# Graph attention with residual norm on eight cores: the last unit's queues in a new order, unit 6's contexts one side group later

## Chip, cores and metric

The kernel runs on all 8 cores of one Trainium2 chip. Each core computes 16 of the 128 graphs and no core talks to another. The metric is the time of the slowest core in microseconds; lower is better. The kernel before takes 227.99 us, the median of 3 runs (227.7 to 228.71).

## Reference

```
h = x
for l in range(2):
    m_left, m_right = h @ W_left[l].T, h @ W_right[l].T
    u = (h @ m_left.T) / sqrt(384) on and above the diagonal, (h @ m_right.T) / sqrt(384) below it
    p = exp(u) * adj;  attention = p / (sum(p) + 1e-10)
    ctx = attention @ (h @ W_lin[l].T + b_lin[l])
    h = relu((ctx - mean) / (std(ddof=1) + 1e-3) * ln_a[l] + ln_b[l])
out = layernorm(x + h)
```

x is (128, 128, 384) in float32 and adj is (128, 128, 128) of zeros and ones.

## Kernel before

Each core takes its 16 graphs in four quads of four. A unit is one layer of one quad, and there are eight: unit 6 is layer 2 of the third quad, unit 7 (`LAST`) layer 2 of the last one. Every matrix product is made of three passes, because each operand is held as a high part (rounded to fp32r by ScalarE) and a low part (the rest, subtracted by VectorE or GpSimd). So each product of TensorE is followed by a copy on ScalarE and a subtraction on VectorE before it can be used.

In a unit, `sides` makes one bank of h @ W_side (unit 7 has twelve half banks, k = 0 to 11, each nine matmuls of 256 columns; the other units six banks of 512); `sides_high` copies it on ScalarE (L625) and `sides_low` subtracts on VectorE (L794). `linear` makes a graph's linear part (nine matmuls of 384 columns), `linear_sum` adds the bias on VectorE (L805), `linear_high` rounds it on ScalarE (L635), `linear_low` takes the rest on GpSimd (L1150; for the last two graphs VectorE does it, L811). `scores` needs the low parts of the sides. `select_scores`, `mask_scores`, `attention` and `attention_low` (L820, L828, L835, L843, VectorE) alternate with `exponentials` and `attention_high` (L644, L653, ScalarE) and make the softmax. `context` multiplies the attention with the linear part. Unit 6's contexts are copied to y by `take_context` (L665, ScalarE), and a context can start only when the one two before it is copied, since there are two banks.

After a unit's contexts comes its normalisation, which runs beside the next unit: `layer_stats` (L855), `layer_moments` (L861, L866), `deviation` (L1161, GpSimd), `layer_den`, `layer_scale`, `layer_bias` (L875, L882, L889), then y = relu(affine) plus the residual (`normalise` L693 on ScalarE, `scale_a` L1172 and `shift_b` L1177 on GpSimd, or `scale_a` and `affine` L911, L919 on VectorE; `add_residual` L933), the second norm's `output_stats`, `output_moments`, `output_variance`, `output_bias` (L941, L948, L955, L961) with `output_rstd` (L1167) on GpSimd, `output_norm` (L671) on ScalarE and a store by SyncE. The tail after unit 7 is the same for that unit, graph by graph, and ends with `end_norm` (L677, L967) and four stores. y has two buffers: unit 7 writes into the one of unit 5, so unit 7's first `normalise` waits until unit 5's store has landed.

There is no scheduler. The order of each engine's queue is that of the calls in its block, waits are semaphores, and each engine works its queue strictly in order. Units 0 to 6 come from loops, and unit 7 is written out by hand with unit 6's normalisation woven in (u = 7, v = 6). Side and linear banks share a ring of four PSUM banks, in the order of `RING_ORDER` and `RING_ORDER_LAST`; a bank is free again when its `sides_low` or `linear_sum` is done.

Of the kernel before, what the change touches and what calls it, by code (L numbers as in the profile page):

```python
# [26 lines left out]
QB = 4  # L27


def gnn_attention_resnorm_kernel(nc, x_nat, x0_t, x_t, adj_pair, w0_blocks, w1_side, w_lin_t, rows, cols, out):  # L30
# [6 lines left out]
    HC = H // P  # L37
    QS = QB * S
    NG = 2 * HC
# [62 lines left out]
    def groups(u):  # L102
# [4 lines left out]
    RING_ORDER_LAST = ([("g", k) for k in range(NG)] + [("l", 0), ("l", 1)] + [("g", k) for k in range(NG, NG + 4)]  # L107
                       + [("l", 2)] + [("g", k) for k in range(NG + 4, 2 * NG)] + [("l", 3)])
# [28 lines left out]
    with ctx:  # L137
# [292 lines left out]
        def _(pe):  # L430
# [132 lines left out]
            linear(LAST, 0)  # L563
            scores(LAST, 0)
            scores(LAST, 1)
            linear(LAST, 1)
            for k in range(NG, 2 * NG):
                sides(LAST, k)
                if k == NG + 1:
                    context(LAST, 0)  # L570
                if k == NG + 2:
                    context(LAST, 1)
                if k == NG + 3:
                    linear(LAST, 2)
            for b in (2, 3):
                scores(LAST, b, range(HC - 1))
            for b in (2, 3):
                scores(LAST, b, range(HC - 1, HC))
            linear(LAST, 3)
            context(LAST, 2)  # L580
            context(LAST, 3)

        @block.scalar
        def _(act):
# [146 lines left out]
            for b in context_after(LAST - 1, -1):  # L731
                take_context(LAST - 1, b)
            for k in range(NG):
                sides_high(LAST, k)
                if k < QB - 1:
                    output_norm(LAST - 2, [k + 1])
                for b in context_after(LAST - 1, k):
                    take_context(LAST - 1, b)
                if k == 3:
                    normalise(LAST - 1, 1)  # L740
            normalise(LAST - 1, 2)
            normalise(LAST - 1, 3)
            linear_high(LAST, 0)
            exponentials(LAST, 0)
            attention_high(LAST, 0)
            for k in range(NG, 2 * NG):
                sides_high(LAST, k)
# [549 lines left out]
```

## Time and profile before

| | |
|---|---|
| median of 3 runs | 227.99 us |
| the profiled execution | 227.42 us |
| its span, first to last instruction of the slowest core | 225.7 us |
| busy: TensorE, VectorE, ScalarE, GpSimd | 209.5, 163.3, 112.6, 110.8 us |
| cores | 225.1 to 225.7 us |

Busy shares are means over the whole span. The change concerns the last 43 us, in which unit 7 and the two tails lie. Starts are microseconds from the span's start. In a timeline row the number in brackets at the end is how long the engine sat idle before the row, and who ended that. Neighbouring instructions on VectorE and ScalarE overlap by some 0.1 us in the records, so the pace of a series is the distance of its starts, which is a little below its durations.

### The profile page before, as it was taken

The page shows a single profiled execution, that of the slowest core. Times are in us where ns is not written, and L with a number is a line of the kernel's source. Part 1 is how long each engine was busy: PE and PEld are TensorE (multiplying, and loading weights), DVE is VectorE, ACT ScalarE, POOL GpSimd, SP SyncE. Part 2 cuts the span into 40 slices and gives each one's busy share as a digit, 9 for nine tenths or more (in the row PEclk, how much of TensorE's full clock was granted, in tenths as well). Part 3 has the DMA queues.
Part 4 walks back from the last instruction along what each step waited for, and adds up shares of the span by engine and source line. Part 5 has one row for each costly group of instructions (what it writes and reads, how often), then busy time and mean ns, then how long its engine had stood idle before and what let it go on. Part 6 is the DMA issues. An engine that isn't in the chain of part 4 may idle for free.

```text
span 225.7 us, 3337 instructions; the slowest of 8 cores (225.1 to 225.7 us)
## 1 busy us (share of the span) xinstructions
PE 209.5 (93%) x1176; PEld 186.3 (83%) x1176; DVE 163.3 (72%) x365; ACT 112.6 (50%) x209; POOL 110.8 (49%) x115
## 2 busy tenths in 40 slices
PE   7899999999999999999999999999999988999700
PEld 2588998899889988899889978899889978989600
DVE  2566877379644885388779946488789967999794
ACT  4448625431539225623586138933586158442752
POOL 2006956461524513451369553461369434787682
PEclk9999999999999999999999999999999999999975
DMA  6998840200233002410331005600310181200042
GB/s 149 283 299 262 231 150 0 96 1 0 72 81 130 0 26 64 130 63 9 81 85 64 0 0 151 131 0 12 79 52 1 31 250 56 85 3 0 0 174 105
DMA packets 11248, 19.22 MB, mean 85 GB/s; under 512 B 1760, under 2 KB 8800, under 8 KB 11232
## 3 DMA queue, kind: packets, MB, share of 16 engines
q1 hardware_dynamic: 10944, 18.62, 28.3%
q10 hardware_dynamic: 288, 0.39, 0.7%
q8 instruction: 9, 0.15, 0.3%
q14 instruction: 7, 0.06, 0.1%
HBM read 12.72 MB, written 3.15 MB: 70 GB/s over the span
## 4 chain that ended last, share of the span: by engine, by line
PE 72%; DVE 14%; ACT 4%; issue 3%; DMA 3%; POOL 2%; POOLq 0%; SPq 0%; DVEq 0%; ACTq 0%
PE ps_r L434 16%; PE ps_r L433 16%; PE ps_r L432 16%; PE ps_u L432 4%; PE ps_u L434 4%; PE ps_u L433 4%; DMA h<-x_t 3%; PE ps_c L432 2%; PE ps_c L434 2%; PE ps_c L433 2%; DVE y L919 2%; PE ps_r L474 2%; PE ps_r L468 2%; PE ps_r L471 2%; DVE y L933 2%
## 5 line engine op out<-in xcount | busy, mean ns | idle before, releaser
L794 DVE TENSOR_TENSOR g_lo<-ps_r,g_hi 128x512 fp32r<-128x512 f32 (+1 forms) x54 | 33.5, 627 | 33.6 <-ACT g_hi L625 33.4
L1150 POOL TENSOR_TENSOR lin_lo<-lin,lin_hi 128x384 fp32r<-128x384 f32 x30 | 30.5, 1031 | 47.6 <-ACT lin_hi L635 47.6
L434 PE MATMUL ps_r<-h_hi,ws_lo 128*128 128x512 f32 (+1 forms) x144 | 52.6, 365 | 0.0
L433 PE MATMUL ps_r<-h_lo,ws_hi 128*128 128x512 f32 (+1 forms) x144 | 52.6, 365 | 0.0
L432 PE MATMUL ps_r<-h_hi,ws_hi 128*128 128x512 f32 (+1 forms) x144 | 52.4, 364 | 0.0
L625 ACT ACTIVATE g_hi<-ps_r 128x512 fp32r<-128x512 f32 (+1 forms) x54 | 29.3, 548 | 27.4 <-PE ps_r L434 21.7
L1145 POOL TENSOR_TENSOR h_lo<-h,h_hi 128x512 fp32r<-128x512 f32 x21 | 29.3, 1407 | 20.5 <-ACT h_hi L594 20.5
L635 ACT ACTIVATE lin_hi<-lin 128x384 fp32r<-128x384 f32 x31 | 15.5, 523 | 34.6 <-DVE lin L805 34.6
L434 PE MATMUL ps_r<-wl_hi,h_lo 128*128 128x384 f32 x96 | 32.3, 336 | 0.0
L433 PE MATMUL ps_r<-wl_lo,h_hi 128*128 128x384 f32 x96 | 32.3, 336 | 0.0
L432 PE MATMUL ps_r<-wl_hi,h_hi 128*128 128x384 f32 x96 | 32.3, 336 | 0.0
L434 PEld LDWEIGHTS ps_r<-h_hi,ws_lo 128*128 128x128 f32 x144 | 27.0, 188 | 4.5
L432 PEld LDWEIGHTS ps_r<-h_hi,ws_hi 128*128 128x128 f32 x144 | 27.1, 188 | 3.7
L433 PEld LDWEIGHTS ps_r<-h_lo,ws_hi 128*128 128x128 f32 x144 | 27.1, 188 | 3.6
L432 PE MATMUL ps_u<-g_hi,h_hi 128*128 128x256 f32 x96 | 26.9, 281 | 1.0 <-DVE g_lo L794 1.0
L433 PE MATMUL ps_u<-g_lo,h_hi 128*128 128x256 f32 x96 | 26.6, 278 | 0.0
L434 PE MATMUL ps_u<-g_hi,h_lo 128*128 128x256 f32 x96 | 26.6, 277 | 0.0
L432 PEld LDWEIGHTS ps_u<-g_hi,h_hi 128*128 128x128 f32 x96 | 18.1, 188 | 1.4 <-DVE g_lo L794 1.2
L432 PEld LDWEIGHTS ps_r<-wl_hi,h_hi 128*128 128x128 f32 x96 | 18.0, 188 | 0.1
L433 PEld LDWEIGHTS ps_r<-wl_lo,h_hi 128*128 128x128 f32 x96 | 18.0, 188 | 0.1
L433 PEld LDWEIGHTS ps_u<-g_lo,h_hi 128*128 128x128 f32 x96 | 18.0, 188 | 0.0
L434 PEld LDWEIGHTS ps_u<-g_hi,h_lo 128*128 128x128 f32 x96 | 18.0, 188 | 0.0
(98 smaller groups left out, 383.0 us busy)
## 6 DMA issues: line engine op xcount, KB each, us to landing
h<-z_t SPq DMA_DIRECT2D x64, 48.0 KB, 1.9
h<-x_t SPq DMA_DIRECT2D x3, 768.0 KB, 8.2
x_res<-x_nat SPq DMA_DIRECT2D x3, 768.0 KB, 5.9
out<-y SPq DMA_DIRECT2D x3, 768.0 KB, 4.1
y<-w_lin_t SPq DMA_DIRECT2D x2, 576.0 KB, 7.7
masks<-adj_pair SPq DMA_DIRECT2D x4, 256.0 KB, 3.3
adj_nat<-adj_pair SPq DMA_DIRECT2D x4, 256.0 KB, 3.8
h<-x_t SPq DMA_DIRECT2D x3, 256.0 KB, 6.0
```

The costliest lines, as they stand in the source:

```text
L432: pe.matmul(out_ap, a_hi, b_hi, start=first, stop=False)
L433: pe.matmul(out_ap, a_hi, b_lo, start=False, stop=False)
L434: return pe.matmul(out_ap, a_lo, b_hi, start=False, stop=last)
L468: pe.matmul(o, a_hi, b_hi, start=c == 0, stop=False)
L471: pe.matmul(o, a_lo, b_hi, start=False, stop=False)
L474: last = pe.matmul(o, a_hi, b_lo, start=False, stop=c == HC - 1)
L625: nc.scalar.activation(g_hi[:, m, bs.start:bs.stop, side * S:(side + 1) * S], group_bank(u, k, bs), ACT.Copy).then_inc(g_hi_done, 1)
L635: nc.scalar.activation(lin_hi[u % 2][:, b, 0:H], lin_sum(u, b), ACT.Copy).then_inc(lin_hi_done, 1)
L794: nc.vector.tensor_tensor(g_lo[at], group_bank(u, k, bs), g_hi[at].bitcast(fp32), ALU.subtract).then_inc(g_lo_done, 1)
L919: nc.vector.scalar_tensor_tensor(y[n][:, b, 0:H], y[n][:, b, 0:H], k_ln[n][:, b:b + 1], b_row, ALU.mult, ALU.add).then_inc(affine_done, 1)
L1145: nc.gpsimd.tensor_tensor(split_chunk(h_lo, u, c), h32_chunk(u, c), split_chunk(h_hi, u, c).bitcast(fp32), ALU.subtract).then_inc(h_lo_don ...
L1150: nc.gpsimd.tensor_tensor(lin_lo[u % 2][:, b, 0:H], lin32[:, b, :], lin_hi[u % 2][:, b, 0:H].bitcast(fp32), ALU.subtract).then_inc(lin_lo_ ...
```

## The change

`RING_ORDER_LAST` is written in another way, but its twelve side banks and four linear banks stand in the same order. On TensorE the four contexts of unit 6 move: before, two stood behind the first side group of unit 7 and one each behind the second and the third; now two stand behind the second and one each behind the third and the fourth. The rest of TensorE's order is the same. The queues of VectorE, ScalarE and GpSimd hold the same instructions for unit 7 as before, in a new order. SyncE's queue is the same, and so are units 0 to 6.

```diff
@@ tensor
-            for b in context_after(LAST - 1, -1):
-                context(LAST - 1, b)
-            for k in range(NG):
-                sides(LAST, k)
-                for b in context_after(LAST - 1, k):
-                    context(LAST - 1, b)
+            u, v = LAST, LAST - 1
+            sides(u, 0)
+            sides(u, 1)
+            context(v, 0)
+            context(v, 1)
+            sides(u, 2)
+            context(v, 2)
+            sides(u, 3)
+            context(v, 3)
...
@@ scalar
+            take_context(v, 0)
+            sides_high(u, 0)
+            sides_high(u, 1)
+            take_context(v, 1)
+            output_norm(v - 1, [1])
+            take_context(v, 2)
+            bias_high()
+            sides_high(u, 2)
...
+            normalise(v, 1)
+            normalise(v, 2)
+            linear_high(u, 0)
+            exponentials(u, 0)
...
+            sides_high(u, 9)
+            normalise(u, 0)
+            sides_high(u, 10)
+            linear_high(u, 2)
+            sides_high(u, 11)
             relu_out(0)
-            exponentials(LAST, 1)
...
+            normalise(u, 1)
+            exponentials(u, 1)
...
+            attention_high(u, 2)
+            linear_high(u, 3)
             relu_out(1)
-            linear_high(LAST, 3)
-            output_norm(LAST - 1, range(QB))
-            normalise(LAST, 2)
...
+            output_norm(v, [0])
+            normalise(u, 2)
+            output_norm(v, [1])
@@ vector
-            layer_stats(v, 1)
-            layer_moments(v, 0)
             sides_low(u, 0)
             sides_low(u, 1)
+            layer_stats(v, 1)
+            sides_low(u, 2)
+            layer_moments(v, 0)
...
             linear_sum(u, 0)
-            add_residual(v, [1])
-            output_stats(v, 0)
+            layer_bias(v, 1)
             select_scores(u, 0)
-            add_residual(v, [2])
             mask_scores(u, 0)
-            output_stats(v, 1)
             attention(u, 0)
...
             select_scores(u, 2)
+            output_variance(v, 0)
             mask_scores(u, 1)
@@ gpsimd
+            bias_low()
             deviation(v, 0)
...
+            linear_low(u, 0)
             shift_b(v, 2)
+            linear_low(u, 1)
+            deviation(u, 0)
             scale_a(v, 3)
```

VectorE at the start of unit 7, before. stat0 and y0 are unit 6's statistics and contexts, g_lo the low part of a side bank of unit 7:

```order
L855 BN_STATS stat0<-y0 128x6 x2
L861 BN_AGGR mv0<-stat0 128x2 x2
L866 TENSOR_SCALAR eps_s0<-y0 128x2
L794 TENSOR_TENSOR g_lo<-ps_r,g_hi 128x2x128 x2
L855 BN_STATS stat0<-y0 128x6
```

The same place now (L874 is `layer_stats`, L813 `sides_low`, L880 and L885 `layer_moments`):

```order
L874 BN_STATS stat0<-y0 128x6
L813 TENSOR_TENSOR g_lo<-ps_r,g_hi 128x2x128 x2
L874 BN_STATS stat0<-y0 128x6
L813 TENSOR_TENSOR g_lo<-ps_r,g_hi 128x2x128
L880 BN_AGGR mv0<-stat0 128x2 x2
L885 TENSOR_SCALAR eps_s0<-y0 128x2
```

The side banks' subtractions moved ahead of the second statistics and of the moments; three of them stand before unit 6's first moments instead of none.

VectorE around the first softmax of unit 7, before (lin32 is `linear_sum`, x_res the residual of unit 6, masks0 the masks of unit 7):

```order
L933 SCALAR_TENSOR_TENSOR y0<-y0,x_res 128x384
L805 TENSOR_TENSOR lin32<-ps_r,row_tab 128x384
L933 SCALAR_TENSOR_TENSOR y0<-y0,x_res 128x384
L941 BN_STATS stat_o0<-y0 128x6
L820 COPY_PREDICATED ps_u<-use_right,ps_u 128x2x128
L933 SCALAR_TENSOR_TENSOR y0<-y0,x_res 128x384
L828 TENSOR_TENSOR ps_u<-ps_u,masks0 128x2x128
L941 BN_STATS stat_o0<-y0 128x6
L835 TENSOR_TENSOR ps_u<-ps_u,masks0 128x2x128
```

The same place now (L952 is `add_residual`, L824 `linear_sum`, L908 `layer_bias`, L839, L847 and L854 the softmax steps):

```order
L952 SCALAR_TENSOR_TENSOR y0<-y0,x_res 128x384
L824 TENSOR_TENSOR lin32<-ps_r,row_tab 128x384
L908 SCALAR_TENSOR_TENSOR nb_ln0<-mv0,k_ln0 128x2
L839 COPY_PREDICATED ps_u<-use_right,ps_u 128x2x128
L847 TENSOR_TENSOR ps_u<-ps_u,masks0 128x2x128
L854 TENSOR_TENSOR ps_u<-ps_u,masks0 128x2x128
```

Two residual additions and two output statistics of unit 6 left the softmax for a place behind it, and unit 6's second `layer_bias` came in.

ScalarE at the start of unit 7, before (y0<-ps_c is `take_context` of unit 6, y1<-y1 `output_norm` of unit 5):

```order
L625 ACTIVATE g_hi<-ps_r 128x2x128
L671 ACTIVATE y1<-y1,nb_o1,rstd_o1 128x384
L665 ACTIVATE y0<-ps_c 128x385 x2
L625 ACTIVATE g_hi<-ps_r 128x2x128
L671 ACTIVATE y1<-y1,nb_o1,rstd_o1 128x384
L665 ACTIVATE y0<-ps_c 128x385
```

The same place now (L675 is `take_context`, L635 `sides_high`, L681 `output_norm`, L649 `bias_high`):

```order
L675 ACTIVATE y0<-ps_c 128x385
L635 ACTIVATE g_hi<-ps_r 128x2x128 x2
L675 ACTIVATE y0<-ps_c 128x385
L681 ACTIVATE y1<-y1,nb_o1,rstd_o1 128x384
L675 ACTIVATE y0<-ps_c 128x385
L649 ACTIVATE bias_hi<-row_tab 128x384
L635 ACTIVATE g_hi<-ps_r 128x2x128 x2
```

The first copy of a context moved to the front, one `output_norm` of unit 5 moved behind two side banks, and `bias_high` came forward from the second half of the unit.

## Rows read from the trace of the kernel before

**Rows 1.** Stretches: busy us (instructions) of PE, PEld, DVE, ACT, POOL; clock, DMA share, GB/s
```profile
185.00:190.00 5.00, 4.30 (x33) 4.09 (x32) 3.16 (x12) 4.69 (x12) 2.54 (x3) 1.00 0.12 42
190.00:200.00 10.00, 10.00 (x78) 9.87 (x76) 9.56 (x24) 4.41 (x11) 7.22 (x8) 1.00 0.21 79
200.00:209.40 9.40, 8.73 (x64) 8.28 (x63) 8.47 (x29) 4.28 (x11) 6.60 (x8) 1.00 0.01 2
209.40:214.00 4.60, 3.62 (x21) 3.25 (x21) 3.82 (x12) 3.14 (x10) 3.55 (x4) 1.00 0.00 0
214.00:219.00 5.00, 0.83 (x3) 0.30 (x2) 4.77 (x21) 3.34 (x6) 3.71 (x6) 0.84 0.40 149
```

**Rows 2.** Timeline of TensorE in unit 7, the rows with a wait
```profile
183.68 0.42 PE L531 MATMUL ps_c<-lin_hi,p_hi 128*128 128x386 f32 x1 [0.69 <-issue]
...
187.17 0.44 PE L432 MATMUL ps_c<-lin_hi,p_hi 128*128 128x386 f32 x1 [0.70 <-ACT y L665]
...
200.46 0.41 PE L531 MATMUL ps_c<-lin_hi,p_hi 128*128 128x386 f32 x1 [0.39 <-issue]
...
210.14 0.39 PE L432 MATMUL ps_u<-g_hi,h_hi 128*128 128x256 f32 x1 [1.03 <-DVE g_lo L794]
```

**Rows 3.** Timeline of VectorE in unit 7, waits and long instructions
```profile
187.15 1.02 DVE L855 BATCH_NORM_STATS2 stat<-y 128x6 f32<-128x384 f32 x2 [1.84 <-ACT y L665]
...
193.22 1.01 DVE L919 SCALAR_TENSOR_TENSOR y<-y,k_ln,row_tab 128x384 f32<-128x384 f32 x1
...
195.49 1.07 DVE L933 SCALAR_TENSOR_TENSOR y<-y,x_res 128x384 f32<-128x384 f32 x1
...
197.53 1.14 DVE L933 SCALAR_TENSOR_TENSOR y<-y,x_res 128x384 f32<-128x384 f32 x1 [0.17 <-POOL y L1177]
...
206.59 0.96 DVE L875 SCALAR_TENSOR_TENSOR den<-sd,eps_s 128x1 f32<-128x1 f32 x1 [0.19 <-POOL sd L1161]
...
207.79 0.86 DVE L889 SCALAR_TENSOR_TENSOR nb_ln<-mv,k_ln 128x1 f32<-128x1 f32 x1
...
209.66 0.42 DVE L794 TENSOR_TENSOR g_lo<-ps_r,g_hi 128x256 fp32r<-128x256 f32 x1 [0.68 <-ACT g_hi L625]
...
213.69 0.56 DVE L811 TENSOR_TENSOR lin_lo<-ps_r,lin_hi 128x384 fp32r<-128x384 f32 x1
...
222.63 0.48 DVE L967 TENSOR_SCALAR y<-y,mv_o,rstd_o 128x384 f32<-128x384 f32 x1 [0.66 <-POOL rstd_o L1167]
```

**Rows 4.** Durations of three VectorE lines over the span: min/median/max in ns
```profile
L933 DVE SCALAR_TENSOR_TENSOR y<-y,x_res x12: 540/546/1139, 121.2 to 201.6; 128x384 f32<-128x384 f32 x12
...
L875 DVE SCALAR_TENSOR_TENSOR den<-sd,eps_s x14: 142/820/1253, 48.4 to 216.7; 128x2 f32<-128x2 f32 x6, 128x4 f32<-128x4 f32 x4, 128x1 f32<-128x1 f32 x4
...
L889 DVE SCALAR_TENSOR_TENSOR nb_ln<-mv,k_ln x7: 144/161/860, 113.8 to 216.1; 128x2 f32<-128x2 f32 x4, 128x1 f32<-128x1 f32 x3
```

**Rows 5.** Timeline of GpSimd beside three of those instructions
```profile
195.12 1.02 POOL L1172 TENSOR_TENSOR y<-y,row_tab 128x384 f32<-128x384 f32 x1 [1.31 <-ACT y L693]
...
197.40 0.86 POOL L1172 TENSOR_TENSOR y<-y,row_tab 128x384 f32<-128x384 f32 x1
...
206.53 1.01 POOL L1172 TENSOR_TENSOR y<-y,row_tab 128x384 f32<-128x384 f32 x1
```

**Rows 6.** Timeline of ScalarE, instructions that the new order moves
```profile
186.03 0.70 ACT L671 ACTIVATE y<-y,nb_o,rstd_o 128x384 f32<-128x384 f32 x1
186.63 0.86 ACT L665 ACTIVATE y<-ps_c 128x385 f32<-128x385 f32 x2
...
201.20 0.54 ACT L639 ACTIVATE bias_hi<-row_tab 128x384 fp32r<-128x384 f32 x1
...
208.69 0.67 ACT L693 ACTIVATE y<-ps_c,nb_ln,k_ln 128x384 f32<-128x384 f32 x1 [1.58 <-DVE nb_ln L889]
```

**Rows 7.** DMA issues: KB each, median us from issue to landing
```profile
out<-y SPq DMA_DIRECT2D x3, 768.0 KB, 4.1
...
h<-x_nat SPq DMA_DIRECT2D x1, 768.0 KB, 8.1
```

More of the change, by code:

```diff
@@ L554, in _ @@
                 linear(u, 3)
-            for b in context_after(LAST - 1, -1):
-                context(LAST - 1, b)
-            for k in range(NG):
-                sides(LAST, k)
-                for b in context_after(LAST - 1, k):
-                    context(LAST - 1, b)
[L563 to L581, printed above, removed]
+            u, v = LAST, LAST - 1
[7 more added lines that the diff above has]
+            context(v, 3)
+            sides(u, 4)
+            sides(u, 5)
+            linear(u, 0)
+            scores(u, 0)
+            scores(u, 1)
+            linear(u, 1)
+            sides(u, 6)
+            sides(u, 7)
+            context(u, 0)
+            sides(u, 8)
+            context(u, 1)
+            sides(u, 9)
+            linear(u, 2)
+            sides(u, 10)
+            sides(u, 11)
+            scores(u, 2, range(HC - 1))
+            scores(u, 3, range(HC - 1))
+            scores(u, 2, range(HC - 1, HC))
+            scores(u, 3, range(HC - 1, HC))
+            linear(u, 3)
+            context(u, 2)
+            context(u, 3)
         @block.scalar
@@ L743, in _ @@
[L743 to L747, printed above, removed]
-                if k == NG:
-                    linear_high(LAST, 1)
-                if k == NG + 1:
-                    bias_high()
-                if k == NG + 3:
-                    normalise(LAST, 0)
-                if k == NG + 4:
-                    normalise(LAST, 1)
-            linear_high(LAST, 2)
@@ L769, in _ @@
+            normalise(u, 2)
+            output_norm(v, [1])
+            output_norm(v, [2])
+            output_norm(v, [3])
+            end_norm(0)
+            end_norm(1)
+            end_norm(3)
         @block.vector
@@ L1077, in _ @@
             attention_low(u, 0)
+            add_residual(v, [1])
+            output_stats(v, 0)
+            layer_stats(u, 0)
+            output_stats(v, 1)
+            layer_moments(u, 0)
+            add_residual(v, [2])
+            sides_low(u, 6)
+            layer_stats(u, 1)
+            sides_low(u, 7)
+            layer_moments(u, 1)
+            layer_den(u, 0)
+            sides_low(u, 8)
+            layer_scale(u, 0)
             output_stats(v, 2)
-            sides_low(u, NG)
+            layer_bias(u, 0)
+            layer_den(u, 1)
+            linear_sum(u, 2)
             add_residual(v, [3])
-            sides_low(u, NG + 1)
-            layer_stats(u, 0)
-            sides_low(u, NG + 2)
-            layer_moments(u, 0)
+            sides_low(u, 9)
+            layer_scale(u, 1)
             output_stats(v, 3)
-            layer_den(u, 0)
             output_moments(v, 0)
-            layer_scale(u, 0)
-            output_variance(v, 0)
-            layer_bias(u, 0)
-            layer_stats(u, 1)
-            sides_low(u, NG + 3)
-            layer_moments(u, 1)
-            linear_sum(u, 2)
-            layer_den(u, 1)
-            output_bias(v, 0)
-            layer_scale(u, 1)
+            sides_low(u, 10)
             layer_bias(u, 1)
-            sides_low(u, NG + 4)
-            sides_low(u, NG + 5)
+            sides_low(u, 11)
             linear_low_last(2)
```

96 lines of the change are left out of this document (47 added, 49 removed).

## Prediction

> **What bounds the kernel now.** I read first the busy time by stretch. Units 0 to 6 do not change, so only the time from 182 us on counts. TensorE is busy all through 190 to 200 us, but loses time in 185 to 190 and again from 200 on [rows 1]. VectorE is nearly as full: 9.56 of 10.00 us, then 8.47 of 9.40, and 4.77 of 5.00 when TensorE has finished [rows 1]. So two engines are close to the bound, and a wait taken out of one helps only if the other follows.
>
> Second, TensorE's timeline shows where it stands still: 0.69 us before unit 6's first context, 0.70 before its third (ScalarE's copy of the first is late), 0.39 before unit 7's first context, 1.03 before the last third of the scores [rows 2]. That is 2.81 us, and with some 0.1 lost at each restart about 3.1.
>
> Third, VectorE's timeline says why. It waits 1.84 us for ScalarE's first copy of a context, and 0.68 for the last side bank's high part [rows 3]; that copy was held up on ScalarE by unit 7's second `normalise`, which waited 1.58 us for VectorE's `layer_bias` [rows 6]. Some of its instructions are also much longer than they need be: `add_residual` takes 1.07 and 1.14 us where the shortest takes 0.54, one `layer_den` 0.96 where the shortest takes 0.14, one `layer_bias` 0.86 against 0.14 [rows 3, 4]. Each of them begins while a GpSimd instruction runs and ends 0.42 us (or, if tiny, at once) after that one's end: 195.12 + 1.02 = 196.14, and the addition ends at 196.56; 197.40 + 0.86 = 198.26 against 198.67; 206.53 + 1.01 = 207.54 against 207.55 [rows 3, 5]. So a VectorE instruction with two SBUF tensors waits for GpSimd's instruction to end. The Trainium skill says so too (SBUF — State Buffer, Who interferes with whom): an instruction with two SBUF inputs and a GpSimd instruction that reads SBUF block each other for the whole instruction. The trace agrees in the three pairs just given.
>
> The chain after the last matmuls runs on VectorE: from `linear_low_last(3)` at 213.69 to the last `end_norm` at 222.63 [rows 3], then a store of some 2.6 us.
>
> **The change, part by part.** I keep the account on VectorE. Between 185.3 us (when its idle time of 1.84 begins) and L811 at 213.69 it has the same instructions before and after, but for one `output_bias` of 0.15 us that moves behind L811. So L811 comes earlier by the idle time and the port waits that go, and nothing else.
>
> *Start of the unit.* With both first side groups ahead of unit 6's contexts, nine matmuls (1.06 us, at 0.118 each) cover TensorE's wait of 0.69. ScalarE now copies the first context directly behind `linear_high`, at 185.8 instead of 186.63, a copy costing about 0.37 of its queue [rows 6]. The third context then waits about 0.15 instead of 0.70, for GpSimd's low part. TensorE is about 1.6 us earlier at the first `linear`. VectorE starts its first statistics at about 186.3 instead of 187.15: idle 1.84 becomes 1.0.
>
> *A new wait.* VectorE's third `sides_low` now follows soon, and its high part stands on ScalarE behind a copy, an `output_norm` (0.60 until the next start), another copy (0.40) and `bias_high` (0.45) [rows 6]. From 185.8: 0.37, two high parts 0.52, 0.37, 0.60, 0.40, 0.45 and the high part itself 0.37 give 188.9. VectorE is ready at 186.3 + 0.47 + 0.33 + 0.33 + 0.47 = 187.9 (the distances of starts for statistics and subtraction, a little below their durations of 0.51 and 0.42 [rows 3]). So 1.0 us of new idle time: all that the start gave VectorE is spent again. TensorE is not hurt, since `linear(7,0)`, which needs that bank, comes at 190.8.
>
> *The first softmax.* Two `add_residual` (1.07 and 1.14 as they ran) and two `output_stats` (0.55 each) no longer stand in it, nearly 3.3 us of other work. Going down the queue at its own pace I get `select_scores` at about 195.4 instead of 196.96 and the high part of the attention at about 197.8, when TensorE gets to the context at 198.2. The wait of 0.39 goes. ScalarE does `normalise(6,2)` first, which waits for the `layer_bias` now behind `linear_sum`; that costs the exponentials 0.4, inside that margin. The displaced work comes back before the last side banks.
>
> *The second half.* `normalise(7,1)` with its wait of 1.58 moves behind the last side bank's copy. The last `sides_low` ends at about 207.45 instead of 210.07, bound by VectorE's own backlog, and TensorE, ready at 206.9, waits about 0.6 instead of 1.03.
>
> *Sum.* VectorE's idle time before is 1.84 + 0.44 + 0.93 + 0.78 = 3.99 us [rows 1]. After it I count 1.0 + 1.0 + about 0.7 in the last softmax and its hand-overs = 2.7. Saved: 1.3. Port waits before: seven instructions, of which five stand in [rows 3], with an excess of 0.40, 0.53, 0.60, 0.80 and 0.70, and two more of about 0.7 and 0.3: 4.0 in all. Laying the new order beside GpSimd's, I find den(6,1) 0.7, bias(6,1) 0.45, residual(6,1) 0.7, den(7,0) 0.15, bias(7,0) 0.5, bias(7,1) 0.1 and `output_variance(6)`, now between select and mask, 0.45: 3.1. Saved: 0.9, rounded down to 0.8 because such coincidences move. L811 comes 2.1 us earlier. The tail holds the same work plus the `output_bias`, which I give 0.1: nothing else is gained there. Unit 6's store leaves about 0.9 later than before, 4 us ahead of the last one, and a store of that size lands in 4.1 [rows 7], so it just clears. **2.0 us** in all: 227.42 becomes 225.4 for the profiled execution. Its own time is 0.6 below the median of the runs, so the median goes from 227.99 to 226.0.
>
> *Bounds.* From above, TensorE's waits: no more than 3.1 us can go, 224.9. From below, the port waits: 17 instructions of VectorE in this stretch can meet GpSimd. GpSimd is busy 7.22 of 10.00 and 6.60 of 9.40 us [rows 1], 0.7 of the time, with instructions of about 0.9; meeting it at random costs 17 x 0.7 x 0.45 = 5.4 us, 2.3 more than counted: then the gain is -0.2, and the time 228.2. I take 2.0, because the queues are fixed and the instructions shift together, but keep both ends.
>
> **Rivals.**
> *A. The waits come back on the shared port.* Each displaced instruction may meet GpSimd again at its new place. If the four residual additions wait 0.5 each as two did [rows 3, 4], where I counted 0.7 for all, and two to four small instructions lose 0.45 more than counted, that eats 2.2 to 3.1 of the 2.0 gained, or 1.5 to 2.2 where half of the additions escape. The page of the Trainium skill named above has the second one fully blocked, whoever it is, and speaks for this case. For it: seven meetings in 24 us before. Against it: GpSimd does no more work than before. Time by the milder half 227.5 to 228.2, no measurable change.
> *B. Slower: the store of unit 5.* `output_norm(5,3)` moves from the first third of unit 7 to about 198.4, so that store is issued at 199.0. `normalise(7,0)`, at 204.35 by my count, may not start before it has landed, and the side bank's copy behind it holds up TensorE. At 4.1 us it lands at 203.1, 1.2 in time. The load of the same size landed in 8.1 [rows 7]. Above 5.3 each microsecond is lost one to one; above 8.5 the kernel is slower by over 0.5%. At 9 it is 229.6. Against it: the DMA share is 0.01 in that stretch [rows 1].
> *C. VectorE follows better.* If the new wait of 1.0 is not there or the port waits halve, the gain nears TensorE's bound: 2.8 us, 225.2.
>
> **How the numbers follow.** Forecast (gain 1.2 to 3.0, C in it) 0.70; A 0.20; B, and other ways to be slower such as a softmax held up on ScalarE, 0.10. A measurement of this kernel tells about 0.5%, 1.1 us, from no change. Most of the forecast's case lies beyond that: faster 0.69, within 0.21, slower 0.10. The likeliest case has 225.0 to 226.8; to leave out no more than 2 in 10 the range reaches into A: 224.9 to 227.9.
>
> **What would show it.** In the changed profile: no wait of TensorE before unit 6's first context; VectorE's first statistics at 186.3, then an idle time near 1 us before the third `sides_low` of unit 7; the first `select_scores` of unit 7 near 195.4; TensorE's wait before the last scores about 0.6, near 207.5; `linear_low_last(3)` near 211.6 and the last `end_norm` near 220.6. The sum of long small instructions on VectorE should be about 3 us. I am wrong if that sum is above 4.5 (A), if `normalise(7,0)` on ScalarE waits for the store (B), or if the tail from L811 on grows by more than 0.5.

## The result, and the profile after

The changed kernel takes 225.2 us, the median of four runs (224.4 to 226.2), beside 228.31 for the kernel before in the same comparison. The ratio is 0.9868, with an interval of 0.9819 to 0.9918: some 3.0 us less, where 2.0 were predicted. By that interval the gain is 1.9 to 4.1 us, so the runs alone don't tell 3.0 from 2.0; the profiled executions, stage by stage, do. The profiled execution took 224.4 us (before 227.42), its span 222.7.

Stretches of the kernel after, columns as in [rows 1]:

```profile
185.00:190.00 5.00, 4.82 (x37) 4.65 (x36) 3.12 (x11) 4.64 (x12) 3.03 (x4) 1.00 0.13 48
190.00:200.00 10.00, 10.00 (x77) 10.00 (x77) 9.15 (x26) 6.21 (x13) 7.26 (x8) 1.00 0.01 3
200.00:209.40 9.40, 9.06 (x67) 8.86 (x67) 9.03 (x33) 3.60 (x8) 6.97 (x8) 1.00 0.22 82
209.40:214.00 4.60, 2.36 (x11) 1.35 (x9) 4.31 (x21) 2.58 (x8) 3.92 (x6) 1.00 0.00 0
214.00:219.00 5.00, 0.00 (x0) 0.00 (x0) 4.74 (x17) 3.63 (x6) 3.89 (x5) 0.72 0.35 128
```

Beside [rows 1], TensorE's first column grew from 4.30 to 4.82 and from 8.73 to 9.06, and it is done before 214, where it still had 0.83 us of work. VectorE went from 8.47 to 9.03 in the second half of the unit: it now carries there what stood in the first softmax.

TensorE's timeline after: the two waits left while the unit is fed, the first matmul of `linear(7,0)` and of unit 7's first context, and the wait for the last softmax.

```profile
186.82 0.42 PE L436 MATMUL ps_c<-lin_hi,p_hi 128*128 128x386 f32 x1 [0.18 <-POOL lin_lo L1169]
...
191.12 0.34 PE L436 MATMUL ps_r<-wl_hi,h_hi 128*128 128x384 f32 x1
...
198.46 0.34 PE L535 MATMUL ps_c<-lin_hi,p_hi 128*128 128x386 f32 x1
...
207.22 0.39 PE L436 MATMUL ps_u<-g_hi,h_hi 128*128 128x256 f32 x1 [0.34 <-DVE g_lo L813]
...
210.85 0.41 PE L535 MATMUL ps_c<-lin_hi,p_hi 128*128 128x386 f32 x1 [0.75 <-issue]
```

Of the four waits in [rows 2], the one before unit 6's first context and the one before unit 7's are gone, the third context waits 0.18 instead of 0.70, and the last third of the scores 0.34 instead of 1.03. The clock was granted in full in all stretches up to 214 us, where TensorE is done.

VectorE's timeline after: the waits and the instructions that answer to [rows 3].

```profile
186.46 0.56 DVE L874 BATCH_NORM_STATS2 stat<-y 128x6 f32<-128x384 f32 x1 [0.97 <-ACT y L675]
...
189.04 0.42 DVE L813 TENSOR_TENSOR g_lo<-ps_r,g_hi 128x256 fp32r<-128x256 f32 x1 [0.90 <-ACT g_hi L635]
...
195.05 0.43 DVE L839 COPY_PREDICATED ps_u<-use_right,ps_u 128x256 f32<-128x256 int32 x1 [0.15 <-PE ps_u L438]
...
197.81 1.35 DVE L952 SCALAR_TENSOR_TENSOR y<-y,x_res 128x384 f32<-128x384 f32 x1
...
207.95 0.65 DVE L839 COPY_PREDICATED ps_u<-use_right,ps_u 128x128 f32<-128x128 int32 x2 [0.32 <-PE ps_u L438]
208.51 0.88 DVE L974 TENSOR_SCALAR var_o<-mv_o 128x4 f32<-128x4 f32 x1
...
211.37 0.56 DVE L830 TENSOR_TENSOR lin_lo<-ps_r,lin_hi 128x384 fp32r<-128x384 f32 x1
...
215.30 0.72 DVE L938 SCALAR_TENSOR_TENSOR y<-y,k_ln,row_tab 128x384 f32<-128x384 f32 x1
216.13 0.56 DVE L952 SCALAR_TENSOR_TENSOR y<-y,h 128x384 f32<-128x384 f32 x1
...
219.87 0.48 DVE L986 TENSOR_SCALAR y<-y,mv_o,rstd_o 128x384 f32<-128x384 f32 x1 [0.66 <-POOL rstd_o L1186]
```

And GpSimd beside the two longest of them:

```profile
197.72 1.02 POOL L1196 TENSOR_TENSOR y<-y,row_tab 128x384 f32<-128x384 f32 x1
...
208.50 0.86 POOL L1191 TENSOR_TENSOR y<-y,row_tab 128x384 f32<-128x384 f32 x1
```

`add_residual` at 197.81 ends at 199.16, 0.42 after GpSimd's end at 198.74; `output_variance(6)` at 208.51 ends at 209.39, just after GpSimd's 209.36. It is the pattern of [rows 3, 5] at new places. The second pair is new in kind, since `tensor_scalar` has one tensor as input. The Trainium skill (SBUF — State Buffer, Who interferes with whom) has it that `tensor_scalar` too can enter modes that take the port pair shared with GpSimd; this trace agrees, 0.88 here against 0.17 for the same instruction before, though it doesn't show in which mode the instruction ran.

Groups of VectorE between unit 7's start and L830: busy us, mean ns.

```profile
L952 DVE SCALAR_TENSOR_TENSOR y<-y,x_res 128x384 f32<-128x384 f32 x4 | 3.0, 748 | 0.0
...
L908 DVE SCALAR_TENSOR_TENSOR nb_ln<-mv,k_ln 128x2 f32<-128x2 f32 (+1 forms) x4 | 1.7, 428 | 0.0
...
L894 DVE SCALAR_TENSOR_TENSOR den<-sd,eps_s 128x2 f32<-128x2 f32 (+1 forms) x4 | 0.6, 148 | 0.0
```

The same groups before, from 185.30 to L811:

```profile
L933 DVE SCALAR_TENSOR_TENSOR y<-y,x_res 128x384 f32<-128x384 f32 x4 | 3.6, 889 | 0.2 <-POOL y L1177 0.2
...
L875 DVE SCALAR_TENSOR_TENSOR den<-sd,eps_s 128x2 f32<-128x2 f32 (+1 forms) x4 | 2.1, 524 | 0.4 <-POOL sd L1161 0.4
L889 DVE SCALAR_TENSOR_TENSOR nb_ln<-mv,k_ln 128x2 f32<-128x2 f32 (+1 forms) x4 | 1.3, 330 | 0.1
```

The four `layer_den` no longer meet GpSimd at all (148 ns each), the additions meet it less, `layer_bias` more.

### The profile page after: what moved, and what is told of

It is laid out like the page before. It is cut to its first block, busy times and chain, and to the rows that moved or that the text cites. A ratio compares the mean times of both kernels' runs of the same rounds, so it can differ in the third digit from the quotient of the medians.

```text
span 222.7 us, 3337 instructions; the slowest of 8 cores (222.0 to 222.7 us)
## 1 busy us (share of the span) xinstructions
PE 208.4 (94%) x1176; PEld 186.1 (84%) x1176; DVE 161.1 (72%) x365; ACT 112.6 (51%) x209; POOL 110.7 (50%) x115
## 4 chain that ended last, share of the span: by engine, by line
PE 72%; DVE 15%; issue 4%; ACT 4%; DMA 2%; POOL 1%; POOLq 0%; DVEq 0%; ACTq 0%
PE ps_r L438 16%; PE ps_r L437 16%; PE ps_r L436 16%; PE ps_u L436 4%; PE ps_u L437 4%; PE ps_u L438 4%; DVE y L952 2%; PE ps_r L478 2%; DMA z_t<-w_blocks 2%; PE ps_c L436 2%; PE ps_r L472 2%; PE ps_c L438 2%; PE ps_c L437 2%; PE ps_r L475 2%; DVE y L938 2%
## 5 line engine op out<-in xcount | busy, mean ns | idle before, releaser
L813 DVE TENSOR_TENSOR g_lo<-ps_r,g_hi 128x512 fp32r<-128x512 f32 (+1 forms) x54 | 33.5, 626 | 33.7 <-ACT g_hi L635 33.5
L635 ACT ACTIVATE g_hi<-ps_r 128x512 fp32r<-128x512 f32 (+1 forms) x54 | 29.0, 548 | 26.1 <-PE ps_r L438 20.5
```

The lines of the kernel that those rows point to most:

```text
L635: nc.scalar.activation(g_hi[:, m, bs.start:bs.stop, side * S:(side + 1) * S], group_bank(u, k, bs), ACT.Copy).then_inc(g_hi_done, 1)
L813: nc.vector.tensor_tensor(g_lo[at], group_bank(u, k, bs), g_hi[at].bitcast(fp32), ALU.subtract).then_inc(g_lo_done, 1)
```

## The experiments

The starts of two executions differ by some tenths of a microsecond, and so do the spans of cores. So I measure from the start of unit 6's last `attention_low` of 512 columns on the same core: everything before it is the same in all kernels. "Select" is the start of unit 7's first `select_scores` and of the pair that follows, "low" `linear_low_last(3)`, "end" the last `end_norm`, "meetings" what VectorE's instructions took beyond their unhindered time between the anchor and "low" (what GpSimd's take longer is not in it), "variance" the duration of `output_variance(6)`. Times repeat to about 0.05 us on all cores, except where two values stand. Two rows leave out cores on which "variance" was 0.16: one of "all but the start" (end 36.70) and two of "`bias_high` later" (end 35.07 and 35.59).

| kernel | ratio, interval | select | low | end | tail (end − low) | meetings | variance |
|---|---|---|---|---|---|---|---|
| before | | 13.26, 27.17 | 29.99 | 38.93 | 8.94 | 3.97 | 0.17 |
| after, 7 cores | 0.9868, 0.9819 to 0.9918 | 11.19, 24.10 | 27.51 | 36.01 | 8.50 | 2.81 | 0.88 |
| after, core 2 | | 11.20, 24.10 | 26.81 | 35.43 | 8.62 | 2.09 | 0.16 |
| TensorE's order alone | 0.9986, 0.9958 to 1.0014 | 12.94, 26.86 | 29.66 | 38.60 | 8.94 | 3.97 | 0.17 |
| start of the unit alone | 1.0018, 0.9994 to 1.0042 | 13.64, 27.55 to 28.6 | 30.37 to 31.4 | 39.3 to 40.3 | 8.94 | 3.9 | 0.17 |
| all but the start | 0.9887, 0.985 to 0.9924 | 12.81, 25.38 | 28.80 | 37.31 | 8.51 | 3.4 | 0.88 |
| old tail on VectorE | 0.9889, 0.9855 to 0.9922 | 11.20, 24.11 | 27.54 or 26.80 | 36.63 or 35.94 | 9.1 | 2.8 or 2.1 | 0.88 or 0.16 |
| additions back in the softmax | 1.0043, 1.0011 to 1.0074 | 13.75, 26.93 to 29.24 | 29.66 to 32.63 | 38.28 to 41.14 | 8.5 | 2.1 to 3.0 | 0.88, mostly |
| `normalise(7,1)` back | 0.9945, 0.9919 to 0.997 | 11.19, 25.21 | 28.60 | 37.11 | 8.51 | 2.8 | 0.85 |
| `output_variance` earlier | 0.9857, 0.9818 to 0.9897 | 11.19, 24.10 | 26.81 | 35.46 | 8.65 | 2.1 | 0.15 |
| and `layer_bias` later | 0.9856, 0.982 to 0.9893 | 11.19, 23.57 | 26.42 | 35.43 | 9.01 | 1.77 | 0.16 |
| `bias_high` later | 0.9884, 0.9846 to 0.9921 | 11.19, 23.77 | 27.19 | 35.70 | 8.51 | 2.0 | 0.88 |
| another tail | 0.9882, 0.9846 to 0.9918 | 11.19, 23.56 | 26.42 | 35.93 | 9.51 | 1.77 | 0.16 |
| the change again | 0.9869, 0.9835 to 0.9902 | 11.19, 24.10 | 26.80 or 27.52 | 35.42 or 36.03 | 8.62 or 8.51 | 2.1 or 2.8 | 0.16 or 0.89 |
| `output_variance` earlier and `bias_high` later | 0.9811, 0.9776 to 0.9847 | 11.19, 23.77 | 26.49 | 35.12 | 8.63 | 1.26 | 0.15 |

### Which part brings the gain

**TensorE's order alone**, the rest as before:

```diff
+            sides(LAST, 0)
+            sides(LAST, 1)
+            context(LAST - 1, 0)
+            context(LAST - 1, 1)
```

> Only TensorE's order changes against the kernel before: unit 6's contexts stand one side group later; ScalarE, VectorE and GpSimd keep their old queues. Theory Q (the gain of 3.0 us needs the queues of VectorE and ScalarE, since VectorE is the bound in 190 to 200 us): TensorE's wait of 0.69 us before unit 6's first context goes, but VectorE's first statistics stay at 187.15, its first softmax select near 197, and TensorE waits the more before unit 7's first context (0.4 grows by about 0.8); ratio 0.998 to 1.002. Rival S (the start of the unit is what gains): TensorE keeps the 0.7 to 1.4 us it wins there to the end; ratio 0.994 to 0.997.

Measured: the end 0.33 earlier in the trace, and in the runs nothing that they can tell (0.9986). TensorE's wait before the first context is gone, but 0.39 before the first scores is new and the 1.03 before the last third stays. The wait before unit 7's first context, which I had expected to grow by 0.8, stays at 0.39 to 0.46: the lead was spent earlier, at the scores.

**The start of the unit alone**, on all four engines (contexts, their copies, the first side banks, `bias_high` and `bias_low`), the rest as before:

```diff
             layer_stats(v, 0)
-            layer_stats(v, 1)
-            layer_moments(v, 0)
             sides_low(u, 0)
             sides_low(u, 1)
+            layer_stats(v, 1)
```

> The change's order on all engines from the start of unit 7 to its sixth side bank, and from there the order of the kernel before (with the two residual additions and two output statistics inside the first softmax, and ScalarE's second normalise of unit 7 ahead of the last side bank). Theory Q: TensorE is about 1.6 us ahead at the first linear, but gives most of it back before unit 7's first context and again at the last scores, where the wait on layer_bias is back; gain 0.3 to 1.2 us, ratio 0.995 to 0.999. Rival S: most of the gain is here, 2 us or more, ratio 0.991 or less.

Measured: no gain, ratio 1.0018, where I had expected some. TensorE arrives early at unit 7's first context and stands still there for 2.38 us, because the two additions are still in the softmax. Its lead is spent at one place. On five of the eight cores matmuls at the lower clock level follow (see the last section), and these end 0.6 to 1.0 us after the three others. TensorE's timeline on core 0:

```profile
200.91 0.42 PE L531 MATMUL ps_c<-lin_hi,p_hi 128*128 128x386 f32 x1 [2.38 <-issue]
```

**All but the start:**

```diff
             sides(u, 0)
-            sides(u, 1)
             context(v, 0)
             context(v, 1)
+            sides(u, 1)
+            context(v, 2)
             sides(u, 2)
-            context(v, 2)
...
```

> The start of unit 7 as in the kernel before, and everything behind its sixth side bank as in the change. Theory Q: TensorE's waits of 0.69 and 0.70 us at the start stay, the one before unit 7's first context and most of that at the last scores go, the tail is 0.4 shorter; gain 1.2 to 2.0 us, ratio 0.991 to 0.995. Together with the run of the start alone the gains add up to less than the 3.0 us of the change, if both parts need each other, and to 3.0 if they are independent. Rival S: gain below 0.7 us, ratio above 0.997.

Measured: more than expected, 0.9887, and 1.62 us at the end of all cores but one. In the traces the parts don't add up: the start alone moves the end by at least +0.4, the rest alone by −1.6, both together by −2.9. With the rest in place the start is worth another 1.3. TensorE's lead counts only where the softmax is there to use it. The runs are coarser: they give the rest alone 2.6 us (1.7 to 3.4) and don't tell it from the whole change, so that the parts need each other is shown by the traces, on all eight cores, and not by the runs.

**The old tail on VectorE**, with the other queues as in the change:

```diff
             linear_low_last(3)
+            output_moments(u, 0)
             layer_stats(u, 2)
-            output_moments(u, 0)
+            output_variance(u, 0)
...
```

> The change, but with VectorE's order behind linear_low_last(3) as in the kernel before (with the output_bias of unit 6 put behind the first moments, since it now lies there). Theory T (the tail's new order itself is worth the 0.44 us by which the stretch from L811 to the last end_norm shrank, 8.94 to 8.50, because its residual addition and affine meet GpSimd less): this kernel has 8.8 to 9.0 us there and is 0.3 to 0.5 us slower than the change, ratio to the kernel before 0.988 to 0.990. Rival U (the shrinkage is a coincidence of where GpSimd stands and not of the order): 8.4 to 8.6 us there, and the time of the change, 0.9868.

Measured: the tail takes 9.1 instead of 8.5 to 8.6, so the order of the tail does matter, by about 0.55 in the traces (the runs, 0.9889 and 0.9868, don't tell the two kernels apart). It is even longer than the 8.94 of before. VectorE's timeline in this kernel, core 0:

```profile
214.65 0.93 DVE L938 SCALAR_TENSOR_TENSOR y<-y,k_ln,row_tab 128x384 f32<-128x384 f32 x1
215.68 0.56 DVE L952 SCALAR_TENSOR_TENSOR y<-y,h 128x384 f32<-128x384 f32 x1
...
217.71 0.56 DVE L952 SCALAR_TENSOR_TENSOR y<-y,h 128x384 f32<-128x384 f32 x1 [0.66 <-POOL y L1196]
```

Here `affine` is held up as long as before, and the last addition then waits 0.66 for GpSimd. In the change neither is so: `affine` takes 0.72, and the addition has its input in time. The tail's gain needs VectorE's order beside GpSimd's (VectorE's new order beside GpSimd's old one was not run).

### What each displaced piece is worth

**The two additions and statistics back in the first softmax:**

```diff
             layer_bias(v, 1)
+            add_residual(v, [1])
+            output_stats(v, 0)
             select_scores(u, 0)
+            add_residual(v, [2])
             mask_scores(u, 0)
+            output_stats(v, 1)
...
```

> The change, with two residual additions and two output statistics of unit 6 put back into the first softmax of unit 7 on VectorE, where the kernel before has them; all else as in the change. Theory Q (what gains is that the softmax no longer waits behind other work, since TensorE now stands ready for it): the second addition waits there for GpSimd's shift_b, and TensorE waits 2 to 2.6 us before unit 7's first context, as in the run with the start alone (2.38); of the 3.0 us of the change 1.5 to 2.2 are gone, ratio 0.993 to 0.997. Rival D (VectorE has the same work in sum, so it catches up behind the softmax): less than 0.7 us lost, ratio below 0.990.

Measured: worse than expected, and slower than before (1.0043). The wait came, a little longer than the 2 to 2.6 expected, 2.87 us on TensorE before unit 7's first context:

```profile
201.32 0.66 PE L535 MATMUL ps_c<-lin_hi,p_hi 128*128 128x386 f32 x1 [2.87 <-issue]
```

What was not expected is behind it. Stretches of this kernel, core 0, columns as in [rows 1] (the last but two is the granted clock):

```profile
200.00:202.00 2.00, 0.68 (x2) 0.70 (x3) 1.62 (x4) 1.44 (x5) 0.02 (x1) 0.59 0.00 0
202.00:204.00 2.00, 2.00 (x10) 2.00 (x10) 1.12 (x4) 1.36 (x3) 1.33 (x2) 0.50 0.33 105
204.00:206.00 2.00, 2.00 (x10) 2.00 (x10) 0.46 (x1) 0.38 (x1) 0.92 (x2) 0.50 0.79 290
206.00:208.00 2.00, 2.00 (x12) 2.00 (x12) 2.00 (x10) 0.39 (x1) 1.40 (x2) 0.70 0.02 6
```

And core 1 of the same execution, with the same wait:

```profile
202.00:204.00 2.00, 2.00 (x18) 2.00 (x18) 1.58 (x6) 1.20 (x4) 1.70 (x3) 1.00 0.51 184
204.00:206.00 2.00, 2.00 (x15) 2.00 (x14) 1.88 (x10) 0.38 (x1) 1.44 (x3) 1.00 0.58 209
```

TensorE is full in both, but on core 0 it does 10 matmuls in 2 us, on core 1 up to 18: the granted clock fell to the lower of its two levels, 1.2 GHz, on the one and stayed at 2.4 on the other. On the four cores whose clock stayed up the end is 38.28 to 39.09, which is 2.9 to 3.1 later than in the change on cores with the same `output_variance`: there the wait costs its whole length, where I had expected 1.5 to 2.2. On the four where the clock fell it is 40.09 to 41.14, and the slowest core is the time. So a wait that VectorE makes can cost more than its length.

**`normalise(7,1)` back ahead of the last side bank's copy:**

```diff
             linear_high(u, 2)
+            normalise(u, 1)
             sides_high(u, 11)
             relu_out(0)
-            normalise(u, 1)
             exponentials(u, 1)
```

> The change, with ScalarE's normalise(7,1) put back ahead of the copy of the last side bank, as in the kernel before. Theory Q: the copy waits for VectorE's layer_bias(7,1), which ends at 206.8 us, and comes near 207.5 instead of 205.55; the last sides_low follows at 207.9 instead of 206.76, TensorE waits about 1.4 us before the last third of the scores instead of 0.34; 0.9 to 1.2 us slower than the change, ratio 0.990 to 0.992. Rival D: that wait lies beside VectorE's backlog and costs less than 0.4, ratio below 0.989.

Measured: 0.9945, a little worse than expected; the end is 1.1 later. TensorE's timeline in this kernel, at the last third of the scores:

```profile
209.50 0.38 PE L436 MATMUL ps_u<-g_hi,h_hi 128*128 128x256 f32 x1 [1.46 <-DVE g_lo L813]
```

The wait of [rows 2] is back, and larger: the chain named in [rows 6] (`layer_bias`, `normalise`, the copy, the subtraction) is the one that the change cut.

### What VectorE loses to GpSimd, and where it can be had back

**`output_variance(6)` two instructions earlier:**

```diff
             sides_low(u, 11)
+            output_variance(v, 0)
             linear_low_last(2)
             select_scores(u, 1)
             select_scores(u, 2)
-            output_variance(v, 0)
```

> The change, with output_variance(6) of VectorE moved from between select and mask of the last softmax to ahead of linear_low_last(2), where VectorE has 0.3 us to spare and GpSimd is idle. Theory P (a VectorE instruction with SBUF operands waits for GpSimd's instruction to end; it took 0.88 us on seven cores and 0.16 on one): it takes 0.15 to 0.2 on all cores, the stretch from select to linear_low_last(3) is 2.6 to 2.7 us on all cores instead of 3.4, and the time is 0.6 to 0.8 us below the change, ratio 0.982 to 0.985. Rival E (the 0.88 is a wait for another thing, such as a PSUM access, that stays in the place): the next instruction there takes it over, no gain.

Measured: VectorE's timeline in this kernel,

```profile
209.07 0.15 DVE L974 TENSOR_SCALAR var_o<-mv_o 128x4 f32<-128x4 f32 x1
209.14 0.55 DVE L830 TENSOR_TENSOR lin_lo<-lin,lin_hi 128x384 fp32r<-128x384 f32 x1
```

It takes 0.15 on every core, and `linear_low_last(3)` starts 0.70 earlier than on the seven cores of the change where it took 0.88, the end 0.55. All cores now do what core 2 did alone. The runs don't show it: 0.9857 beside 0.9868, where 0.982 to 0.985 was expected.

**The same, and `layer_bias(7,1)` behind the last side bank:**

```diff
+            sides_low(u, 11)
             layer_bias(u, 1)
-            sides_low(u, 11)
+            output_variance(v, 0)
...
```

> The kernel with the early output_variance, and layer_bias(7,1) moved behind the last sides_low, where it no longer stands with its port wait of 0.46 us between the last two side banks. Theory P and Q together: the last sides_low comes 0.5 us earlier, TensorE's wait of 0.34 before the last third of the scores goes and it is 0.4 us earlier there; 1.0 to 1.2 us below the change, ratio 0.980 to 0.983. Rival F (the softmax behind it is bound by linear(7,3) and the hand-overs): only the gain of the early variance, 0.982 to 0.985.

Measured: `linear_low_last(3)` comes 0.39 earlier still, and the tail is 0.36 longer, so the end is the same (35.43), and the ratio too (0.9856, where 0.980 to 0.983 was expected). In VectorE's timeline of core 3 the small instruction at the tail's head has met GpSimd:

```profile
211.54 0.68 DVE L980 SCALAR_TENSOR_TENSOR nb_o<-mv_o,rstd_o 128x4 f32<-128x4 f32 x1
```

It took 0.15 in the change. A meeting removed came back one stage later.

**`bias_high` and `bias_low` later**, out of the way of the third side bank:

```diff
             take_context(v, 2)
-            bias_high()
             sides_high(u, 2)
...
             sides_high(u, 4)
+            bias_high()
             sides_high(u, 5)
```

> The change, with ScalarE's bias_high put between the fifth and the sixth side bank's copy, where ScalarE waits for TensorE anyway, and GpSimd's bias_low behind the second deviation. It stood ahead of the third bank's copy, for which VectorE waits 0.90 us. Theory Q (from unit 6's third context to the last third of the scores TensorE has no wait, and VectorE's first softmax select waits for TensorE, so this idle time lies off the path): VectorE's idle time shrinks from 0.90 to about 0.5 there and the select still comes 11.2 us behind unit 6's attention_low; the end at 36.0 behind it, as in the change; ratio 0.985 to 0.989. Rival G (my account before the result, in which VectorE is the bound all through and this wait costs its full length): 0.4 us less than the change.

Measured: VectorE's timeline in this kernel,

```profile
189.95 0.43 DVE L813 TENSOR_TENSOR g_lo<-ps_r,g_hi 128x256 fp32r<-128x256 f32 x1 [0.50 <-ACT g_hi L635]
...
199.19 0.55 DVE L952 SCALAR_TENSOR_TENSOR y<-y,x_res 128x384 f32<-128x384 f32 x1
```

The idle time before the third side bank shrinks from 0.90 to 0.50, and the first select doesn't move (11.19), since TensorE sets it. The end comes 0.31 earlier all the same, where I had expected no gain, from the other row: the addition that took 1.35 now takes 0.55. GpSimd's timeline beside it:

```profile
199.20 1.42 POOL L1196 TENSOR_TENSOR y<-y,row_tab 128x384 f32<-128x384 f32 x1
```

The meeting isn't gone, it has changed sides. In the change GpSimd's instruction starts 0.09 us before the addition and VectorE is held up; here it starts 0.01 us behind, and it takes 1.42 where the same instruction takes 0.87 undisturbed. What GpSimd lost there does not show at the end. It is so on seven cores; on core 1 the addition still takes 1.44 and GpSimd's instruction 1.01. The runs don't tell this kernel from the change (0.9884 and 0.9869).

**Another tail**, on top of the kernel with both `output_variance` and `layer_bias` moved, to bring its 0.39 through to the end: `output_bias(6)` and `output_bias(7,0)` later on VectorE, an addition of GpSimd behind a `deviation`.

```diff
             layer_bias(u, 2)
+            output_bias(v, 0)
             output_stats(u, 1)
-            output_bias(u, 0)
...
             layer_scale(u, 3)
+            output_bias(u, 0)
```

> The kernel with the early output_variance and the later layer_bias, and the tail in a further order: GpSimd does deviation(7,2) ahead of its second residual addition and deviation(7,3) ahead of output_rstd(7,0), VectorE does output_bias(6) behind layer_bias(7,2) and layer_den(7,3) ahead of output_bias(7,0), ScalarE does normalise(7,2) ahead of output_norm(6,0). Theory H (in that kernel 0.35 us won before linear_low_last(3) were given back because output_bias(6) waits 0.53 us for GpSimd and GpSimd's residual addition stands ahead of the deviation): the stretch from linear_low_last(3) to the last end_norm is 8.2 to 8.6 us instead of 9.01, ratio 0.980 to 0.984. Rival I (the tail is bound by the three hand-overs at its end, whatever stands ahead): 8.9 or more, ratio 0.985 or more.

Measured: the tail takes 9.51, a microsecond more than the change's, with 1.43 us of meetings in it. My plan of who meets whom in the tail was wrong. That one attempt failed doesn't show that no better tail exists; and tails of 8.5 to 9.5 us in these kernels speak against the rival, by which its last hand-overs bind it whatever stands ahead.

**The change again**, on one chip with the last two kernels:

> The change once more, unaltered, on the same chip as the two others, as their reference. Ratio within 0.982 to 0.992, last end_norm 35.4 us behind unit 6's attention_low on cores where output_variance(6) takes 0.16 us and 36.0 where it takes 0.88.

Measured: 0.9869, as the first time. Only the cores on which `output_variance(6)` is cheap differ: cores 0, 2, 3 and 6 here, core 2 alone in the first profile.

**`output_variance` earlier and `bias_high` later**, the two edits that moved the end:

> The change with both edits that shortened the way to the last end_norm in the trace: output_variance(6) ahead of linear_low_last(2), and bias_high later. On the one core of the run with the later bias_high where output_variance took 0.16 us instead of 0.88, the last end_norm lay 35.07 us behind unit 6's attention_low, against 36.01 on seven of eight cores of the change. If the two add up, all cores show 35.0 to 35.2, the slowest core gains 0.9 us on the change, ratio 0.981 to 0.985. If the tail takes part of it back, as it did in the kernel with the later layer_bias, 35.4 to 35.5, ratio 0.984 to 0.988.

Measured: they add up. The end is at 35.12 on all eight cores, the meetings are down to 1.26, and the ratio is 0.9811 (0.9776 to 0.9847), the median 224.66 us. VectorE's timeline:

```profile
199.02 0.55 DVE L952 SCALAR_TENSOR_TENSOR y<-y,x_res 128x384 f32<-128x384 f32 x1
...
207.94 0.15 DVE L974 TENSOR_SCALAR var_o<-mv_o 128x4 f32<-128x4 f32 x1
```

Both long instructions are short. The addition is so because it starts 0.01 us ahead of GpSimd's instruction, which takes 1.42 here too, on all eight cores. That is the close order that fell the other way on one core of the kernel with `bias_high` later alone, so the 1.26 is partly luck, while the early `output_variance` is not: GpSimd is idle there. This is the fastest version, 0.9 us ahead of the change in the traces. In the runs its interval and that of the change, repeated, just overlap.

## Why the prediction was right, and where its sizes were off

The forecast case came, with a gain at the upper end of its range. Its steps, as put on record, beside the profile after (whose clock of starts is 0.18 later at the anchor, 183.86 against 183.68):

| step | predicted | measured |
|---|---|---|
| TensorE's wait before unit 6's first context | gone | gone |
| third context waits | 0.15 | 0.18 |
| TensorE's lead at `linear(7,0)` | 1.6 | 1.64 (192.58 + 0.18 − 191.12) |
| first statistics, idle before | 186.3, 1.0 | 186.46, 0.97 |
| new idle time, third `sides_low` | 1.0 | 0.90 |
| first `select_scores` | 195.4 | 195.05 |
| unit 7's first context | 198.2, no wait | 198.46, no wait |
| wait before the last scores | 0.6, near 207.5 | 0.34, at 207.22 |
| `linear_low_last(3)` | 2.1 earlier | 2.48 earlier |
| VectorE's meetings with GpSimd | 4.0 to 3.1 | 3.97 to 2.81 |
| tail | 0.1 longer | 0.44 shorter |
| last store, from the last `end_norm` on | same | 0.24 shorter |

**The term that was mis-sized is the tail.** I wrote that it holds the same work plus an `output_bias`, so that "nothing else is gained there". It measured −0.44 where I gave +0.1, which is more than half of the missing microsecond. In it, too, an order sets who meets GpSimd: before, the last `affine` took 0.93 and the addition 1.17, now 0.72 and 0.56. VectorE's timeline before:

```profile
217.50 0.93 DVE L919 SCALAR_TENSOR_TENSOR y<-y,k_ln,row_tab 128x384 f32<-128x384 f32 x1
...
218.53 1.17 DVE L933 SCALAR_TENSOR_TENSOR y<-y,h 128x384 f32<-128x384 f32 x1
```

These two long rows were there to be read, and I treated the tail as a sum of work. The kernel with the old tail shows that VectorE's order is what counts there, given GpSimd's new one. The rest of the missing microsecond is 0.4 up to `linear_low_last(3)` and some 0.2 from the last `end_norm` on, less the 0.18 by which the anchor came later.

**The account up to `linear_low_last(3)`** had the right total within 0.4, from parts that were off in both directions. VectorE's idle time went from 3.99 to 3.34, so 0.65 was saved and not 1.3. Its busy time fell from 24.40 to 22.55, by 1.85: 1.16 of it meetings, 0.15 the `output_bias` that moved, and about 0.5 in small differences of overlap that I haven't put down to single rows. Meeting by meeting I was right for the second addition (0.7 foreseen, 0.81), `layer_bias(7,0)` (0.5, 0.44) and, roughly, `output_variance(6)` (0.45, 0.73). I was wrong for both `layer_den` (0.85, none), `layer_bias(6,1)` (0.45, 0.21) and `layer_bias(7,1)` (0.1, 0.46), and one of `layer_moments` (none, 0.18) I had not listed. That the errors cancelled, 3.05 foreseen and 2.8 found, is luck: the sum was right, and the list behind it was not.

**The new idle time** came as predicted but does not have the price that I gave it. I booked it as time lost on VectorE. The kernel with `bias_high` later takes 0.4 of it away, and the first select stays at 11.19 behind the anchor. There the select waits 0.15 for TensorE in the change: VectorE was not the last at that point. This may also be why the select came earlier than my walk down VectorE's queue gave.

**Rival A** (the meetings come back) did not happen as a whole: 2.8, against the 4.5 that would have shown it. But its mechanism is there, in one instruction: `output_variance(6)`, moved between select and mask, costs 0.73, and on the core where it misses GpSimd the end is 0.58 earlier. **Rival B** (the store of unit 5) did not happen. SyncE and ScalarE after:

```profile
199.02 17.71 SPq L393 DMA_DIRECT2D out<-y  x2
```

```profile
203.94 0.67 ACT L703 ACTIVATE y<-ps_c,nb_ln,k_ln 128x384 f32<-128x384 f32 x1 [1.71 <-DVE nb_ln L908]
```

The store was issued at 199.02 (199.0 foreseen) and `normalise(7,0)` started at 203.94 behind VectorE's `layer_bias`, not behind the store. With a landing of 4.0 us, the median of such stores in this trace, it had some 0.9 us in hand. The rival was real: where the additions stood in the softmax, ScalarE waited for it on core 1.

```profile
206.15 0.68 ACT L703 ACTIVATE y<-ps_c,nb_ln,k_ln 128x384 f32<-128x384 f32 x1 [1.36 <-DMA out<-y]
```

**Rival C**, a gain of 2.8 near TensorE's bound, is nearest in size: 3.0, with TensorE 3.1 earlier at the last scores. But neither of its two conditions was met, as the idle time was there and the meetings fell by 0.3 of their sum.

**The upper bound** of 3.1 from TensorE's waits was too low, though the time did not pass it. TensorE came 3.1 earlier at the last scores and still waited at two places, so more than 3.1 was there to be won. Its restarts cost more than the 0.1 that I gave them. Before, the matmul ahead of the last wait:

```profile
208.84 0.28 PE L434 MATMUL ps_u<-g_hi,h_lo 128*128 128x256 f32 x1
```

From its start to the next at 210.14 [rows 2] it is 1.30, and 0.12 is the pace, so 1.18 was lost for a wait noted as 1.03, and some 0.1 more at the start behind it. Counted so, TensorE lost 4.3 us before at the places of [rows 2], up to and with the last scores, and 1.3 in the change. The bound also left out that the tail could shorten by itself.

**A sum in rival A** is off: where half of the four additions escape, its terms give 1.2 to 2.1 us eaten and not 1.5 to 2.2. Nothing measured hangs on it.

## What to carry to other kernels

Where two engines are both nearly full, a lead given to one is worth nothing until the other's queue lets it through: here, in the traces, one part alone brought nothing, the other 1.6 us, both 2.9. Walk the new order of VectorE beside that of GpSimd up to the last instruction, the tail included, and look at the small instructions too, since a 0.15 us instruction can cost 0.9. The meetings were not forecast one by one here, and their sum only by errors that cancelled. A meeting removed may come back a stage later, or on the other engine, so measure each version, and look at both engines' rows.

## What the runs showed of the hardware

**The clock after a wait.** A wait of TensorE of 2.38 us (start of the unit alone) or 2.87 us (additions back) was followed on some cores by matmuls at the lower clock level, on others of the same execution not. In the first kernel core 3 had a granted clock of 0.50 from 202 to 204 us and core 0 had 1.00; in the second core 0 had 0.50 from 202 to 206 us and core 1 had 1.00. The first kernel's stretch on core 3, then on core 0:

```profile
202.00:204.00 2.00, 2.00 (x11) 2.00 (x10) 1.53 (x4) 0.00 (x0) 0.31 (x1) 0.50 0.00 0
```

```profile
202.00:204.00 2.00, 2.00 (x18) 2.00 (x17) 2.00 (x7) 0.39 (x1) 0.44 (x1) 1.00 0.00 0
```

In the first kernel the five cores with the drop end 0.6 to 1.0 us after the others. In the second the four with it end 1.0 to 2.3 us after three of the others; the fourth, core 1, is earlier still, as its `output_variance(6)` took 0.16. Behind waits of up to 1.5 us it was not seen in unit 7 in these kernels. What decides between the cores was not settled.

**A tie that falls differently on each core.** `output_variance(6)` starts 0.01 us from the start of a GpSimd instruction (208.51 and 208.50). It takes 0.88 on seven cores and 0.16 on one, and in the repeat of the same kernel on four and four. The Trainium skill (SBUF — State Buffer, Who interferes with whom) states that whoever issues first takes the pair for the whole instruction and the other is fully blocked; the 0.88 beside a GpSimd instruction of 0.86 agrees with the blocking, and the two values with the order of issue, though the trace doesn't show the issue itself. The addition in the kernel with `bias_high` later is a second such pair, and shows both sides: either VectorE's instruction takes 1.44 and GpSimd's 1.01, or VectorE's 0.55 and GpSimd's 1.42. Since the slowest core is the time, such a tie costs the worse of its two outcomes nearly always.
